# Graph attention with sorted edges: the order inside a round, the chunk preparation, and who scales and joins the last sums

**Trace summary.** The page is one execution under the profiler, slowest core; times in us unless marked ns, Lnnn a source line. Parts: engine busy times, 40 slices in busy tenths (PEclk is TensorE's granted clock), DMA queues, the critical chain, the costliest instruction groups (busy, mean ns, idle before and its releaser), DMA issues.

```text
span 2493.6 us, 29384 instructions
## 1 busy us (share of the span) xinstructions
PE 1273.3 (51%) x5845; PEld 1093.0 (44%) x5845; DVE 1684.8 (68%) x6877; ACT 666.5 (27%) x2160; POOL 1646.9 (66%) x1714
## 2 busy tenths in 40 slices
PE   6710455555555555474556445444544445445665
PEld 4500344544444444474545434443443344334552
DVE  8997787788778875686666645554555456544787
ACT  3320222322232223203324223222322232223106
POOL 1007577777777777777767777777777777777025
PEclk8755565556556656666666666666666566656668
DMA  3023122222222222233222222222222222222233
GB/s 134 1 105 79 39 52 54 54 56 54 54 53 55 54 63 55 56 109 105 56 45 56 55 54 55 56 55 55 54 56 55 55 54 56 55 54 54 83 111 103
DMA packets 92094, 156.63 MB, mean 63 GB/s; under 512 B 29177, under 2 KB 61285, under 8 KB 91415
## 3 DMA queue, kind: packets, MB, share of 16 engines
q0 software_dynamic: 53152, 110.66, 19.7%
q1 hardware_dynamic: 38040, 43.90, 5.2%
q10 hardware_dynamic: 732, 0.20, 0.0%
HBM read 134.36 MB, written 20.28 MB: 62 GB/s over the span
## 4 chain that ended last, share of the span: by engine, by line
POOL 45%; DVE 24%; issue 19%; PE 8%; DVEq 2%; ACT 1%; DMA 1%; SPq 0%; ACTq 0%; POOLq 0%
POOL ring L570 45%; DVE nodes_sb L1212 8%; PE bank L883 3%; DVE first_keys L1094 3%; DVE first_keys L1095 3%; DVE spread L1207 2%; DVE late_keys L1095 2%; DVE late_keys L1094 2%; PE bank L864 1%; PE bank L852 1%; PE bank L824 1%; DVEq L1201 1%; DVE stats L1281 1%; PE bank L792 0%; DVE late_keys L1276 0%
## 5 line engine op out<-in xcount | busy, mean ns | idle before, releaser
L570 POOL DMA_INDIRECT ring<-node_table,gather_at x1661 | 1591.3, 958 | 702.9 <-issue 504.4
L883 PE MATMUL bank<-ring,spread 128*128 x3712 | 786.3, 387 | 411.7 <-DVE nodes_sb L1212 331.2
L883 PEld LDWEIGHTS bank<-ring,spread 128*128 128x128 f32 x3712 | 703.7, 286 | 486.8 <-issue 485.9
L1207 DVE TENSOR_SCALAR spread<-iota_row,places 128x128 f32<-128x128 f32 x1856 | 565.2, 305 | 359.1 <-PE bank L883 333.3
L1212 DVE SCALAR_TENSOR_TENSOR nodes_sb<-nodes_sb,drops,bank 128x130 f32 x1856 | 646.3, 348 | 5.4 <-issue 3.0
L670 ACT ACTIVATE ring<-ring,weights 128x129 f32<-128x129 f32 x1664 | 496.3, 390 | 3.5 <-issue 0.4
L694 ACT ACTIVATE weights<-bank 128x40 f32<-128x40 f32 x42 | 8.5, 203 | 961.9 <-PE bank L845 961.9
L1177 DVE TENSOR_TENSOR_SCAN run_max<-pen,bank 40x128 f32<-40x128 f32 x42 | 17.3, 412 | 289.9 <-PE bank L831 289.9
L824 PE MATMUL bank<-ended,ones 40*128 40x40 f32 x376 | 85.4, 397 | 187.9 <-DVE ended L1048 187.9
L824 PEld LDWEIGHTS bank<-ended,ones 40*128 40x128 f32 x376 | 79.8, 311 | 197.7 <-issue 197.7
L1094 DVE TENSOR_TENSOR late_keys<-late_keys 128x256 f32<-128x256 f32 x291 | 122.2, 420 | 4.5 <-ACT late_keys L628 1.7
(11 more groups left out here) (171 smaller groups left out, 1112.1 us busy)
## 6 DMA issues: line engine op xcount, KB each, us to landing
ring<-node_table,gather_at POOLq DMA_INDIRECT x1661
ring<-kept_sums SPq DMA_DIRECT2D x14, 455.0 KB, 5.2
node_table<-ring SPq DMA_DIRECT2D x1, 6347.7 KB
nodes_sb<-in_x SPq DMA_DIRECT2D x10, 625.0 KB
kept_sums<-nodes_sb SPq DMA_DIRECT2D x2, 2600.0 KB
ring<-in_x SPq DMA_DIRECT2D x10, 448.0 KB, 6.0
out<-ring SPq DMA_DIRECT2D x10, 448.0 KB
k<-sorted_keys SPq DMA_DIRECT2D x126, 20.0 KB
```

Of the source, the lines that this page charges most:

```text
L570: pool.indirect_dma_start(out=chunk_rows[c % RING][:, t, :], out_offset=None, in_=table[:, :], in_offset=bass.IndirectOffsetOnAxis(ap=gath ...
L883: last = pe.matmul(tile_ps(slot), lhsT=spread[:, slot, :], rhs=ring[:, bass.ds(got[slot], ROW)], start=True, stop=True)
L1207: return dve.tensor_scalar(spread[:, slot, :], iota_row[:, :], places[r % 2][:, t:t + 1], None, ALU.is_equal)
```

**Old kernel.**

| what | value |
|---|---|
| time, median of 3 runs | 2495.72 us (2492.99 to 2502.05) |
| the profiled execution, its time / its span | 2495.45 / 2493.6 us |
| busy: VectorE / GpSimd / TensorE / ScalarE | 1684.8 / 1646.9 / 1273.3 / 666.5 us |
| gathers (line 570) | 1661, 958 ns each, 504.4 us of "issue" between them |
| spread (line 1207) | 1856, 305 ns each |
| sort exchange of the second set (lines 1094 and 1095) | 291 pairs, 420 and 418 ns each |

**Computes.**

```python
messages = x[col]                                  # x: 12500 x 128 fp32
gate = messages @ W_gate.T + b_gate
h = messages @ W_lin.T + b_lin
seg_max = jax.ops.segment_max(g, row, num_segments=n)
e = jnp.exp(g - seg_max[row])
denom = jax.ops.segment_sum(e, row, num_segments=n) + 1e-16
pooled = jax.ops.segment_sum((e / denom[row])[:, None] * h, row, num_segments=n)
return _layernorm(x + pooled @ W_out.T + b_out)
```

**Modification.**

- In all rounds the next round's ended-block count (`sum_ended`), slot placing (`place_slots`) and row choice (`choose_rows`) run between the batches of slots; before, rounds with a chunk did them ahead of the slots. ScalarE weighs the first batch of rows before it keeps the drops.
- Three chunks, not two, are prepared before the rounds, and a round prepares the chunk three rounds ahead. 64 sort steps of the second set, not 104, come before the rounds, the third preparation after the first 24 of them.
- At the end ScalarE scales the sums of groups 0 to 2; GpSimd scales the other eleven groups, and begins after the last comparison of maxima.
- In each group VectorE joins four blocks only. For the other three TensorE adds the fresh sums in PSUM with a third product, and statistics and normalisation read them there. Eight PSUM banks serve four groups in turn.

```diff
 SORT_ROUNDS = 13
-SORT_AHEAD = 104
+SORT_AHEAD = 64
+FIRST_AHEAD = 24
 PREPS = 3
...
 FINAL = ((0, 56), (56, BLOCKS))
+EARLY = 3
+JOINED = 4
...
 def prepared_in(r):
-    if r + 2 < FIRST_CHUNK[1] + PREPS:
-        return r + 2
+    if r + PREPS < FIRST_CHUNK[1] + PREPS:
+        return r + PREPS
     h, n = set_of_round(r)
...
 def prepared_upto(r):
-    return 2 + sum(prepared_in(q) is not None for q in range(r))
+    return PREPS + sum(prepared_in(q) is not None for q in range(r))
...
         def tail_banks(g):
-            for k, blocks in enumerate((slice(0, 4), slice(4, GB))):
+            for k, blocks in enumerate((slice(0, JOINED), slice(JOINED, GB))):
                 many = blocks.stop - blocks.start
-                yield end_bank[2 * (g % 2) + k][:, 0:many * FEAT].rearrange("p (c f) -> p c f", f=FEAT), blocks
+                yield end_bank[2 * (g % Z) + k][:, 0:many * FEAT].rearrange("p (c f) -> p c f", f=FEAT), blocks
+
+        def result_of(g, c):
+            if c < JOINED:
+                return mixed[g % Z][:, c, :]
+            return end_bank[2 * (g % Z) + 1][:, (c - JOINED) * FEAT:(c - JOINED + 1) * FEAT]
...
-            for g in range(GROUPS):
+            pool.wait_ge(maxes_ready, 2)
+            for g in range(EARLY, GROUPS):
                 blocks = slice(g * GB, (g + 1) * GB)
...
                 if g >= Z:
+                    pool.wait_ge(all_mixed, g - Z + 1)
                     pool.wait_ge(out_ready, g - Z + 1)
...
+            def scale_early(g):
+                act.wait_ge(tail_in[kept_load[g]], 16 * loads_in[kept_load[g]])
+                for c in range(GB):
+                    n = g * GB + c
+                    last = act.activation(kept_at[g][:, c, 1:WIDTH], kept_at[g][:, c, 1:WIDTH], ACT.Copy, scale=kept_scale[:, n:n + 1])
+                last.then_inc(early_kept, 1)
+                for c in range(GB):
+                    n = g * GB + c
+                    last = act.activation(mixed[g][:, c, :], sums[:, n * ROW + 1:n * ROW + WIDTH], ACT.Copy, scale=fresh_scale[:, n:n + 1])
+                last.then_inc(early_fresh, 1)
+
             copy_prep(0)
             copy_prep(1)
-            for step in turnings(late_order[:SORT_AHEAD]):
+            for step in turnings(late_order[:FIRST_AHEAD]):
+                copy_turned(*step)
+            copy_prep(2)
+            for step in turnings(late_order[FIRST_AHEAD:SORT_AHEAD]):
                 copy_turned(*step)
...
                     keep_ends(c)
+                    act.wait_ge(weights_ready, c + 1)
+                    weigh_batch(c, 0)
                 keep_drops(r)
-                if c is not None:
-                    act.wait_ge(weights_ready, c + 1)
-                for b in range(min(6, many)):
+                for b in range(1, min(6, many)):
                     weigh_batch(c, b)
...
                     share_sets(0)
+                    act.wait_ge(dens_ready, 1)
+                    for g in range(EARLY):
+                        scale_early(g)
                 if r == FIRST_ROUND[1] - 1:
...
                 for c in range(GB):
-                    act.activation(x_at[g][:, c, :], mixed[g % Z][:, c, :], ACT.Identity,
+                    act.activation(x_at[g][:, c, :], result_of(g, c), ACT.Identity,
                                    scale=inv_std[g % 2][:, c:c + 1], bias=shift[g % 2][:, c:c + 1])
...
                 pe.wait_ge(rows_gathered[c % RING], 16 * sum(tiles_of(d) for d in range(c % RING, c + 1, RING)))
+                pe.wait_ge(places_ready, r + 1)
                 pe.nop(nofuse=True)
...
                     last.then_inc(tiles_summed, 1)
-                    if chunk_of(r) is None and r + 1 < ROUNDS:
+                    if r + 1 < ROUNDS:
                         if b == 1:
...
             turn_prep(1, 0)
-            for step in turnings(late_order[:SORT_AHEAD]):
+            for step in turnings(late_order[:FIRST_AHEAD]):
+                turn(*step)
+            turn_prep(2, 0)
+            for step in turnings(late_order[FIRST_AHEAD:SORT_AHEAD]):
                 turn(*step)
...
                 if chunk_of(r) is not None:
-                    sum_ended(r + 1)
                     turn_softmax(r)
                 choose_drops(r)
-                if chunk_of(r) is not None:
-                    choose_rows(r + 1)
                 sum_slots(r)
...
                 pe.wait_ge(tail_in[x_load[g]], 16 * loads_in[x_load[g]])
-                pe.wait_ge(kept_scaled, g + 1)
-                if g >= 2:
-                    pe.wait_ge(resid_ready, g - 1)
+                pe.wait_ge(*((early_kept, g + 1) if g < EARLY else (kept_scaled, g - EARLY + 1)))
+                if g == 2:
+                    pe.wait_ge(sums_added, slots_upto(ROUNDS) + 2 * BATCH)
+                if g >= Z:
+                    pe.wait_ge(out_ready, g - Z + 1)
                 pe.nop(nofuse=True)
-                for ps, blocks in tail_banks(g):
-                    pe.matmul(ps, lhsT=ident[:, :], rhs=x_at[g][:, blocks, :], start=True, stop=False)
-                    last = pe.matmul(ps, lhsT=ident[:, :], rhs=kept_at[g][:, blocks, 1:WIDTH], start=False, stop=True)
-                last.then_inc(x_mixed, 1)
+                (near, near_blocks), (far, far_blocks) = tail_banks(g)
+                pe.matmul(near, lhsT=ident[:, :], rhs=x_at[g][:, near_blocks, :], start=True, stop=False)
+                pe.matmul(near, lhsT=ident[:, :], rhs=kept_at[g][:, near_blocks, 1:WIDTH], start=False, stop=True).then_inc(x_mixed, 1)
+                pe.matmul(far, lhsT=ident[:, :], rhs=x_at[g][:, far_blocks, :], start=True, stop=False)
+                pe.matmul(far, lhsT=ident[:, :], rhs=kept_at[g][:, far_blocks, 1:WIDTH], start=False, stop=False)
+                pe.wait_ge(*((early_fresh, g + 1) if g < EARLY else (pooled_ready, g - EARLY + 1)))
+                pe.nop(nofuse=True)
+                pe.matmul(far, lhsT=ident[:, :], rhs=mixed[g % Z][:, far_blocks, :], start=False, stop=True).then_inc(all_mixed, 1)
...
             def join(g):
-                dve.wait_ge(pooled_ready, g + 1)
+                dve.wait_ge(*((early_fresh, g + 1) if g < EARLY else (pooled_ready, g - EARLY + 1)))
                 dve.wait_ge(x_mixed, g + 1)
-                for ps, blocks in tail_banks(g):
-                    here = mixed[g % Z][:, blocks, :]
-                    dve.tensor_tensor(here, here, ps, ALU.add)
-                dve.drain().then_inc(resid_ready, 1)
+                (near, blocks), _ = tail_banks(g)
+                here = mixed[g % Z][:, blocks, :]
+                dve.tensor_tensor(here, here, near, ALU.add)
+                dve.drain()
...
                 for c in range(GB):
-                    dve.bn_stats(stats[:, c, :], mixed[g % Z][:, c, :])
+                    if c == JOINED:
+                        dve.wait_ge(all_mixed, g + 1)
+                    dve.bn_stats(stats[:, c, :], result_of(g, c))
                 dve.drain()
...
                 spread_batch(0, b, at)
-            for step in late_order[:SORT_AHEAD]:
+            for step in late_order[:FIRST_AHEAD]:
+                sort_step(*step)
+            prepare(2, 1)
+            for step in late_order[FIRST_AHEAD:SORT_AHEAD]:
                 sort_step(*step)
...
                 if chunk_of(r) is not None:
-                    place_slots(r + 1)
                     dve.wait_ge(weights_ready, chunk_of(r) + 1)
...
                         spread_batch(r, b, at, (r, b - 2))
-                    if b == 3 and chunk_of(r) is None and r + 1 < ROUNDS:
+                    if b == 3 and r + 1 < ROUNDS:
                         place_slots(r + 1)
...
                         find_places(r + 1)
```

More of the change, by code:

```diff
@@ L377, in graph_attention @@
         turn_bank = (bank[4], bank[7])
-        end_bank = (bank[4], bank[7], bank[5], bank[6])
+        end_bank = (bank[4], bank[7], bank[5], bank[6], bank[0], bank[1], bank[2], bank[3])
         def tile_ps(slot):
@@ L409, in graph_attention @@
         tail_in = [sem(f"tail_in{k}") for k in range(1 + RING)]
-        x_mixed, maxes_ready, shares_ready = sem("x_mixed"), sem("maxes_ready"), sem("shares_ready")
-        kept_scaled = sem("kept_scaled")
-        dens_ready, pooled_ready, resid_ready = sem("dens_ready"), sem("pooled_ready"), sem("resid_ready")
+        x_mixed, all_mixed, maxes_ready, shares_ready = sem("x_mixed"), sem("all_mixed"), sem("maxes_ready"), sem("shares_ready")
+        kept_scaled, early_kept, early_fresh = sem("kept_scaled"), sem("early_kept"), sem("early_fresh")
+        dens_ready, pooled_ready = sem("dens_ready"), sem("pooled_ready")
         var_ready, std_ready, norm_ready, out_ready = sem("var_ready"), sem("std_ready"), sem("norm_ready"), sem("out_ready")
```

**After the run.** Run time went down by 1.3%.

The changed kernel takes 2465.76 us (median of 4, 2457.09 to 2474.76) against 2495.92 us (median of 4, one execution more than in the table above) before: ratio 0.9865, 95% interval 0.9838 to 0.9893. The profiled execution took 2457.09 us, span 2455.3, and belongs to the first group, as did the profiled one of before.

The account below looks back on a forecast made before the run. GpSimd's issue of 1661 row gathers, about 1.25 us each, was taken to set the pace between first and last gather. Savings of 17.7 + 10 + 9 + 5 = 42 us gave 2454 us, range 2442 to 2468.

Parts of the forecast that it names:

- the wait for chunk 2's row numbers: GpSimd's single 17.7 us gap between gathers; preparing chunk 2 ahead removes it and moves all later gathers: -17.7 us.
- ring space: GpSimd's four waits, 12.1 us, nearly all where the second set begins; shorter rounds return about 7 us.
- The order inside the rounds: Count and row choice move behind the slots' start: 2 us off rounds not gather-bound, -10 us in all.
- ScalarE's scalings: Last round: eight VectorE spreads beside GpSimd's scalings take 1.46 us, mean 0.305; ScalarE scaling instead gives back 9 us.
- The joins: One of two operations goes from each of 14 joins, 0.46 us each, less about 0.1 for PSUM statistics: -5 us.
- The counter-case: Moved sort steps stretch sorting rounds from 48 to 54 us; GpSimd waits about 45 us, time 2497; slower given 0.02.

**Why the prediction was right, and where it was not.**

**The main cause.** GpSimd's 1661 gathers set the pace from 190 to 2300 us, and the change took 27.1 us of standstill out of them (29.8 to 2.7 us). The prediction took 17.7 us for the wait for chunk 2's row numbers and 7 for ring space; these were the two gaps that closed, with 17.7 and 9.4 us. That the standstill is the cause is shown by putting it back: with two chunks prepared and 104 sort steps before the rounds a wait of 21.8 us returned, and the time rose by 15.2 us (2458.6 to 2473.9 us; in both kernels VectorE drained, that is, waited for its earlier operations to end, before every fourth of those steps). The time rose by less than the wait because the gathers themselves took 11.7 us less, with fewer sort steps in the rounds.

**Which part closed the gap.** The prediction gave it to the third preparation. With that undone alone, the four shorter of ten executions took 2456 to 2458 us, no more than with it (the other six were 27 us longer by a held gather, see below); with the 104 sort steps put back alone, the median was 2459.5 us and GpSimd waited for no row numbers. Either one is enough, since the earlier start of the rounds also brings chunk 2's preparation to about the time when GpSimd needs it. The sum was right, the attribution too narrow.

**The order inside the rounds: 10 us forecast.** The prediction moved the count of ended blocks and the choice of rows behind the start of the slots, for 7 us of waiting for ring space and 3 us in the last rounds. The wait for ring space fell by 9.4 us and the last rounds, from the last gather to the first scaling, by 5.7. The size of the step was low: a round not held up by gathers lost 3.2 to 3.7 us (40.7 to 41.2, now 37.5), not 2. The timelines put the extra down to work that now overlaps: with the count of ended blocks out of the way, TensorE turns the next chunk's gates 2 us before VectorE's last addition ends. With the old order put back alone the rounds took 41 us again and the ring wait was 9.0 us. What that cost is less sure: 8.8 us in the one execution that was profiled, once the 16.4 us of a held gather (see below) are taken off, and some 14 us in the other four if none of them held a gather, which no trace shows.

**ScalarE's scalings: 9 us forecast, 9.8 measured** (30.5 to 20.7 us from the first scaling to the last shares). The mechanism is in the trace: a spread beside GpSimd's scaling took 1.46 us, beside ScalarE's 0.29. No run undid this part alone.

**The joins: 5 us forecast, 0.7 measured.** This term failed. The prediction took one of two operations off each of 14 joins, 0.46 us, less 0.1 us for statistics read from PSUM; no row showed that 0.1, and the seven statistics of a group took 1.47 us with three of them read from PSUM, against 1.45 before. The join itself did shrink, from 1.15 to 0.69 us, and a group that nothing disturbs now takes 3.63 us, against 4.14 before. But five of the fourteen `shift` operations (a small operation of each group, with two inputs) ran into GpSimd's scaling and took 1.13 to 1.52 us in place of 0.17 (before, three took 0.49), and one operation of the last shares took 1.72 us in place of 0.22. From first to last join both kernels need 57.2 us. GpSimd now begins its groups right at the first join, not 30 us ahead of it, so it works beside VectorE at other moments. This is read from the timelines; no run took GpSimd's scaling away. The Trainium skill ("SBUF — State Buffer", section "Who interferes with whom") has it that a VectorE instruction with two inputs in SBUF contends with a GpSimd instruction that reads SBUF, and that one with at most one input there does not, as long as it is outside the 2-port performance modes. The trace agrees on both: `shift`, with two inputs, took up to 1.52 us, while four statistics with one input in SBUF each, begun inside a scaling of GpSimd, took 0.87 us together, as they do alone. The spread that was held to 1.46 us reads one tensor and a column of scalars; whether it ran in such a mode no trace shows.

**What the sum left out.** The gathers themselves became 5.9 us longer. Seven of them in the rounds of the first set took 1.32 to 2.66 us in place of 0.95, 6.7 us more in all; the three longest lasted until the two or three sort steps beside them were over. More sort steps in the rounds have a part in it: with the 104 steps put back alone the gathers took 4.6 us less. They are not all of it, since with the old order put back alone, and its held gather taken off, they took 5.7 us less. And one gather can be held up for the whole of VectorE's unbroken run of sort steps before the rounds: 28.23 us with the third preparation undone, and 17.32 us with the old order put back, where the steps before the rounds are the changed kernel's. The second accounts for the distance of the changed kernel's two groups, 2454 to 2461 and 2471 to 2475 us, though none of its own longer executions was profiled. With VectorE drained before every fourth step all five executions took 2455 to 2462 us. In the kernel before the two groups are only about 10 us apart; that fits a gather of 28 us of which the 17.7 us gap absorbed most, but no trace of such an execution of it was at hand.

**What was luck.** The median of 2465.8 us lies in the forecast range, up to 2468, but it is the middle between two groups of two executions each: the shorter ones lie at the forecast 2454 us and up to 7 above, and with one more of the longer kind the median would have been past the range. The two profiled spans differ by 38.3 us, near the forecast 42, since errors offset each other: the order gave 5.1 us more than forecast, the scalings and the first gather 1.7 more, the joins 4.3 less, and the gathers took 5.9 that the sum did not have.

**The counter-case** was that the sort steps moved into the rounds would stretch a sorting round from 48 to 54 us and make GpSimd wait for ring space, for 2497 us (its own terms, 45 us of waiting against the 42 gained, give 2499). It did not come: the first five rounds took 47.7 us each, later ones 51 to 53 at the pace of the gathers, with 0.3 us of waiting for ring space in the first set. With 104 steps put back ahead of the rounds they took 45 us, against 48 before: the moved steps cost 2.7 us a round, and the new order gives back about as much.

**What to carry to other kernels.**

Where one engine's stream of small transfers sets the pace, count its standstills and close them; it is worth little to argue which of two causes closes one until each has been undone alone. When times fall into two groups, look for one instruction of unusual length before reading a median: with the third preparation undone alone the median rose by 17.6 us, just as a theory had forecast that the shorter executions then refuted. And take a held instruction off before pricing anything else in the same execution. Work that is moved to another engine's idle time should be checked for what it now runs beside: by the timelines the gain on the joins was lost to two-input operations waiting for GpSimd.

**What the runs showed of the hardware.**

- An indirect gather on GpSimd, 0.94 us alone, took 28.23 and 17.32 us beside an unbroken run of VectorE's two-input exchanges (0.42 us each, started every 0.335 us). It was not slowed in proportion but held until the run ended; in other executions of the same code the gathers slip in between at 1.04 us each. In the rounds the same happens on a small scale: 2.65 us beside a run of three sort steps. The same section of the Trainium skill infers that such exchanges do not stall the making of descriptors on GpSimd. Here the gather as a whole was stalled, and the measurement decides; but a gather also reads its row numbers from SBUF, and no run tells which of the two was held.
- Drains before every fourth sort step, eight exchanges apart, were enough: in the profiled execution no gather beside them took over 1.22 us, and five of five executions ended at 2455 to 2462 us.
- Statistics read from PSUM cost about as much as from SBUF: seven took 1.47 us with three of them in PSUM, 1.45 us with all in SBUF. A group that nothing disturbs fell by 0.51 us (4.14 to 3.63) with the one join of 0.46 us left out.
